# Result rows of a mixture-of-experts layer numbered by partition, and read back in pieces of 2 KB

**Trace summary.** The page is one execution under the profiler, slowest core; times in us unless marked ns, Lnnn a source line. Parts: engine busy times, 40 slices in busy tenths (PEclk is TensorE's granted clock), DMA queues, the critical chain, the costliest instruction groups (busy, mean ns, idle before and its releaser), DMA issues. The chain is left out here.

```text
span 1092.4 us, 19722 instructions
## 1 busy us (share of the span) xinstructions
PE 971.4 (89%) x6464; PEld 682.5 (62%) x6464; DVE 801.7 (73%) x2171; ACT 694.8 (64%) x1738; POOL 706.1 (65%) x550
## 2 busy tenths in 40 slices
PE   2879999999999999999999999999999727999970
PEld 2546676666665666666676667666665526999870
DVE  4668888987898888879888988888788324444325
ACT  3558868885887588758867876778687303434323
POOL 4757666688678767876787688678767230555560
PEclk8689999999999999999999999999999967999995
DMA  4940100001001010000000011000100102334428
GB/s 148 324 141 20 30 21 21 23 25 33 21 24 35 23 31 23 28 30 21 26 32 24 24 33 33 20 23 28 32 20 23 42 10 65 111 108 126 124 64 238
DMA packets 68376, 60.84 MB, mean 56 GB/s; under 512 B 11143, under 2 KB 54446, under 8 KB 68032
## 3 DMA queue, kind: packets, MB, share of 16 engines
q1 hardware_dynamic: 63680, 52.12, 15.7%
q0 software_dynamic: 4608, 7.62, 2.1%
HBM read 40.26 MB, written 21.31 MB: 56 GB/s over the span
## 5 line engine op out<-in xcount | busy, mean ns | idle before, releaser
L614 DVE CUSTOM_DVE_ANT_0 bank_s<-bank_s,hidden 128x128 f32<-128x128 f32 (+3 forms) x512 | 237.0, 510 | 86.8 <-PE bank_s L849 86.8
L727 ACT ACTIVATE prob<-bank_s,negm 128x128 f32<-128x128 f32 (+3 forms) x512 | 263.4, 524 | 16.4 <-DVE negm L614 16.4
L445 POOL TENSOR_TENSOR swp<-sc,sinw 128x512 f32<-128x512 f32 x128 | 164.2, 1305 | 72.6 <-DVE sc L679 72.0
L849 PE MATMUL bank_s<-qkT 64*128 64x128 f32 (+3 forms) x1024 | 211.1, 489 | 0.0
L422 POOL TENSOR_TENSOR rot<-rot,swp 128x1024 f32<-128x1024 f32 x64 | 152.4, 2381 | 83.1 <-DVE rot L631 82.9
L890 PE MATMUL bank_t<-ident,prob 128*128 128x128 f32 x1280 | 190.8, 280 | 13.3 <-DVE probT L593 13.3
L435 POOL TENSOR_TENSOR rstd<-ssv,half 128x16 f32<-128x16 f32 x64 | 186.6, 2916 | 5.0
L750 ACT ACTIVATE raw<-bank_m 128x384 f32<-128x384 f32 x248 | 121.4, 490 | 101.2 <-PE bank_m L871 101.1
L890 PEld LDWEIGHTS bank_t<-ident,prob 128*128 128x128 f32 x1280 | 143.8, 142 | 44.4 <-DVE probT L593 26.2
L911 PE MATMUL bank_o<-probT,raw 128*64 128x512 f32 (+3 forms) x1024 | 156.0, 448 | 7.8 <-DVE outT L603 6.3
L911 PEld LDWEIGHTS bank_o<-probT,raw 128*64 128x64 f32 x1024 | 69.6, 139 | 108.6 <-issue 91.7
(11 more groups left out here) (126 smaller groups left out, 1584.8 us busy)
## 6 DMA issues: line engine op xcount, KB each, us to landing
invT<-inverse SPq DMA_DIRECT2D x128, 128.0 KB
w<-in_w SPq DMA_DIRECT2D x32, 256.0 KB, 3.0
packed<-empty SPq DMA_DIRECT2D x10, 516.0 KB, 5.9
xe<-packed SPq DMA_DIRECT2D x16, 322.5 KB, 4.1
results<-empty SPq DMA_DIRECT2D x8, 512.0 KB, 6.7
inverse<-rinvT SPq DMA_DIRECT2D x256, 1.0 KB
rows<-results SPq DMA_DIRECT2D x16, 256.0 KB, 5.3
x<-in_x SPq DMA_DIRECT2D x8, 256.0 KB, 2.9
```

The costliest lines, as they stand in the source:

```text
L445: last = g.tensor_tensor(out=dst[:, :, :, lo:lo + D // 2], in0=src[:, :, :, hi:hi + D // 2], in1=tab[:, :, None, lo:lo + D // 2].to_broadc ...
L614: v.tensor_tensor_reduce(out=bank_s[:, q % 2, h, 0:(q + 1) * P], in0=bank_s[:, q % 2, h, 0:(q + 1) * P], in1=hidden[:, T - (q + 1) * P:T], ...
L727: return a.activation(prob_tile(h, q), bank_s[:, q % 2, h, 0:(q + 1) * P], ACT.Exp, scale=-1.0, bias=negm[:, q, h:h + 1], accum_out=psums[ ...
L849: last = t.matmul(bank_s[:, q % 2, h, 0:keys], qkT[D * h:D * h + D, par, 0, q * P:keys], qkT[D * h:D * h + D, par, 1, 0:keys], start=True, ...
```

**Timings so far.**

- median of 3 runs: 1093.59 us
- the profiled execution: 1094.17 us, span 1092.4 us
- PE, VectorE, ScalarE, GpSimd busy: 971.4, 801.7, 694.8, 706.1 us
- reads of `results` (issued by SyncE): 16 x 256 KB, 5.3 us from issue to landing (median)
- fill of `packed` and of `results` at the start: 10 x 516 KB and 8 x 512 KB
- indirect stores to `results` (issued by GpSimd): 80, 981 ns each

**Reference program.**

```python
    x = x + attn(layernorm(x), wqkv, wo, q_norm_w, k_norm_w)
    # feed-forward, on layernorm(x) as x2d
    logits = x2d @ router_w.T + router_b
    vals, idx = jax.lax.top_k(logits, k)
    gates = jax.nn.softmax(vals, axis=-1)
    ...
    slot = flat_e * capacity + pos
    packed = buf[:E * capacity].reshape(E, capacity, d)
    h = jax.nn.gelu(jnp.einsum('ecd,edf->ecf', packed, w1) + b1[:, None, :], approximate=False)
    expert_out = jnp.einsum('ecf,efd->ecd', h, w2) + b2[:, None, :]
    gathered = eflat[jnp.clip(slot, 0, E * capacity - 1)]
    out = (gathered * w).reshape(tokens, k, d).sum(axis=1)
```

**Modification.** The goal of token (b, t, p) was k 4096 + 512 b + 128 t + p, and is k 4096 + 512 b + 4 p + t. The view through which `results` is read follows: partition p of a batch now reads four rows that lie side by side. The tokens themselves, `x` and the output stay where they were.

```diff
                 for par in range(2):
-                    g.iota(xn2[:, par, :, :, C:ROW], pattern=[[TOKENS, TOPK], [P, TPB], [0, 1]], base=(par - 2) * T,
-                           channel_multiplier=1, allow_small_or_imprecise_dtypes=True)
+                    g.iota(xn2[:, par, :, :, C:ROW], pattern=[[TOKENS, TOPK], [1, TPB], [0, 1]], base=(par - 2) * T,
+                           channel_multiplier=TPB, allow_small_or_imprecise_dtypes=True)
...
-    results_view = results.rearrange("(k b t p) c -> p k b t c", k=TOPK, b=B, p=P)
+    results_view = results.rearrange("(k b p t) c -> p k b t c", k=TOPK, b=B, p=P)
```

**Effect.** New time over old: 0.9977, so close to no change.

The changed kernel took 1091.4 us (median of 22 runs), the kernel before 1093.89 us in the same series (22 runs). The ratio is 0.9977, with a 95% interval of 0.9971 to 0.9984: faster by 0.23%, or 2.5 us of 1093.59, and by 1.7 to 3.2 us at the interval's ends.

What follows compares the result with a forecast made beforehand. The prediction took the tail to wait on DMA and then on VectorE. Savings of 1.0 us at VectorE, 0.5 at the first batch and 0.2 at the last store sum to 1.7: 1091.9 us, 8 in 10 between 1090.9 and 1093.3.

Steps and rivals of the forecast that it cites:

- The price of a piece: Tail reads of result rows: near 400 GB/s with 2 KB pieces, so 4.19 MB take 10.5 us instead of some 14.5.
- The first batch earlier: Start of the tail's reads: the first batch, 512 KB, arrives about 0.5 us earlier by the two rates.
- VectorE no longer starved: Tail's combines: 14.74 us at 1.80 us a batch plus about 0.34 us first wait, instead of 15.74; returns 1.0 us.
- The last output store: End of the tail, 4.06 us from last add to end of span: a less full queue saves 0.2 us.
- The scattered addresses cost nothing: Scattered stores of the results: number, size and issue time stay, only their addresses lie farther apart; no time counted.
- late landings of the scattered rows: Rows scattered four apart land later, doubling the 2.33 us from last store to reads: 1095.9 us; chance of slower 0.06.

**Why the prediction was right in direction and size, and which terms were off.**

The cause of the 0.23% is the size of the pieces in which the result rows are read back. With the new numbering kept and the rows landing in 512-byte pieces (a wider pitch of the tile in SBUF), the kernel took 1093.8 us, ratio 0.9999 to before (0.9991 to 1.0008): no gain is measured, where pieces of 2 KB gave a ratio of 0.9977 (0.9971 to 0.9984).

The tail in three parts, in us, from one profiled execution of each kernel:

| kernel | first read issued to first combine | first combine to end of last add | last add to end of span | sum |
|---|---|---|---|---|
| before | 3.87 | 15.74 | 4.06 | 23.67 |
| the change | 3.44 | 15.32 | 2.99 | 21.75 |
| the change, pieces of 512 bytes | 4.53 | 15.21 | 3.89 | 23.63 |
| the change, output stores held back | 3.37 | 15.53 | 2.73 | 21.63 |
| before, two stores between the reads | 3.86 | 17.28 | 2.76 | 23.90 |

The same executions, by when VectorE begins a batch, in us from the issue of the first read:

| kernel | 2nd batch | 6th | 7th | 8th | end of last add |
|---|---|---|---|---|---|
| before | 5.93 | 13.45 | 15.77 | 17.75 | 19.61 |
| the change | 5.93 | 13.35 | 15.13 | 16.90 | 18.76 |
| the change, pieces of 512 bytes | 7.02 | 14.33 | 16.10 | 17.88 | 19.74 |
| the change, output stores held back | 6.18 | 13.49 | 15.27 | 17.04 | 18.90 |
| before, two stores between the reads | 7.32 | 14.63 | 16.69 | 19.07 | 21.14 |

Point by point:

- **The price of a piece: right, a little high.** The prediction took 290 GB/s for pieces of 512 bytes and, from the fills at the kernel's start, near 400 for 2 KB. With the output stores held back, the 2 KB reads ran at 379 GB/s alone, once the first 5 us were over; the 512-byte reads of before ran at 291. The issue of the reads was not the limit: before, the first ones were issued 0.55 us apart (1069.15 to 1069.70), which is 477 GB/s, more than DMA moved. The Trainium skill, DMA: Bandwidth & Descriptors, section "Specifications", gives 512 bytes or more as the transfer that reaches line rate; here pieces of 512 bytes did not reach the rate of 2 KB, and the measurement decides. Its section "Why small descriptors are slow (HBM only)" counts a byte-proportional part of 32 bytes a cycle and about 3 cycles per packet. By that, an estimate, 2 KB would be (19 x 4) / 67 = 1.13 times as fast as 512 bytes; the trace agrees in direction, with 379 / 291 = 1.30.
- **The first batch earlier: it came so, and returned nothing.** The prediction counted 0.5 us as saved because the first batch arrives sooner at the higher rate. It did start 3.87 - 3.44 = 0.43 us sooner, but the second batch starts 5.93 us after the first read in both kernels, and the sixth at 13.45 and 13.35. Nor was the rate higher at first: 1.10 MB had passed 5 us after the first read, 1.09 before.
- **VectorE no longer starved (idle for want of rows): over-sized.** 1.0 us was forecast, on the step that faster reads would keep it busy at 1.80 us a batch from the first one on. From the first combine to the end of the last add it got 15.74 - 15.32 = 0.42 us. The second batch began 1074.78 - 1072.29 = 2.49 us after the first: in the stretch from 1072.3 to 1074.8 the 2 KB reads ran at 302 GB/s only. From the fourth batch on VectorE sets the pace, with 1.78 us a batch (1082.20 to 1083.98). The two terms together were forecast at 1.5 us and gave 19.61 - 18.76 = 0.85 us. Nearly all of it arose at the last two batches: before, VectorE waited for the reads of the seventh batch, which shared the queue with output stores by then; after the change those reads had landed in time.
- **The last output store: under-sized, and the largest term of all.** From the last add to the end of the span the prediction saved 0.2 us, for a queue "that is less full", and gave no working for the size. It was 4.06 - 2.99 = 1.07 us. Before, 4.19 MB of reads and 2.1 MB of stores shared a queue that ran at 314 to 338 GB/s from the last add (1088.34) until about 1090.4, so the last store waited behind others. After, the rate had fallen to 34 to 46 GB/s just after the last add (1087.61), and the last store found a nearly empty queue. What failed is the step that counted nearly all of the gain on the reads' side: the time that 2 KB pieces save on DMA is handed on to the stores, which stand in the same queue.
- **The scattered addresses cost nothing: right.** From the last scattered store's issue to its landing the chain of waits has 2.25 us before and after, and the kernel with the new addresses and 512-byte pieces has the time of before. The slower outcome that the prediction named, late landings of the scattered rows, did not come.

That the sum came out near is in part luck, as two errors nearly cancel: 0.85 us where 1.5 were forecast and 1.07 where 0.2 were give 1.92 us in the profiles, against 1.7 forecast, and 2.5 us (1.7 to 3.2) by the ratio of the medians. The time forecast, 1091.9, was near the measured 1091.4. The prediction gave 0.61 to a change within 0.2% and 0.33 to a larger gain; the measured 0.23% (0.16 to 0.29%) lies across that border.

That the output stores are issued earlier (8.75 us after the first read, 12.32 before) is a companion and not the cause. With the stores held back to 11.83 us the changed kernel took 1091.34 us, ratio 0.9975 (0.9966 to 0.9983). In the kernel before, two stores put earlier, between the reads, left 1093.36 us, ratio 0.9993 (0.9983 to 1.0004), which excludes the whole gain but not a part of it; in its trace the last store was done 1.3 us sooner after the last add, and the last add came 1.5 us later.

One thing stays open: with the wider pitch the first combine came 4.53 us after the first read, against 3.87 before. Part of what that kernel lost at its start may be the pitch's own doing. The price of the piece does not rest on that start: from 3.87 to 11.8 us after the first read DMA moved 291 GB/s in that kernel, 291 before and 348 in the change.

**What to carry to other kernels.**

Where a run of reads and a run of stores share one queue and the busy digits stay at 9 to the end, sum the bytes of both at the rate that each piece size shows: time saved on the reads returned at the last store here (1.07 us), too. A transposed numbering of rows that only this kernel writes and reads can turn four short pieces into one; here, where the rows are scattered anyway, it cost nothing. The gain stops where the engine that consumes them takes over: here at 1.78 us a batch on VectorE.

**What was not expected.**

The 2 KB reads did not run evenly. In the changed kernel they moved 302 GB/s from 1072.3 to 1074.8 us and 352 from 1074.8 to 1077.6, with no store among them; with the output stores held back, 379 from 1073 to 1079.8. The slow stretch lies early among the reads, where it starves the second batch, by 0.34 us in one run and 0.67 us in the other. It does not belong to the 2 KB pieces alone: the second batch was starved by 0.35 us with the new numbering and 512-byte pieces, and by 1.32 us in the kernel before with two stores put between the reads, ahead of those stores. What slows it is open; no run was made for it.

The 512-byte reads feed VectorE nearly well enough: at 291 GB/s the 512 KB of a batch take 1.80 us, what VectorE needs. In the run with the new numbering and 512-byte pieces, first combine to last add took 15.21 us, less than the 15.32 us with 2 KB. There the loss lay at both ends: 4.53 us to the first combine and 3.89 us after the last add.
